# Banded attention's mask moved from TensorE to GpSimd, with unread products in TensorE's waits

## The chip, the cores and the metric

The kernel runs on the eight cores of one Trainium2 chip, each with its own copy of the program. The metric is the device time in microseconds of the slowest core. A TensorE product that nothing reads is called an unread product here; the kernel issues some of them while TensorE would wait. The granted clock is that of TensorE, as a share of 2.4 GHz.

## The reference

Four sequences of 1024 rows of 128 go through two layers. Layer 1 is `x + s * silu(g)` with two branches on the normalised rows. The s branch normalises again, adds a banded softmax attention (16 heads of 8, row r of a block of 128 sees keys r+1 to r+128 of the previous and its own block) and a chunked linear attention, then an MLP. The g branch is a ternary feed-forward network with its own normalisation. Layer 2 normalises, does causal attention with 16 heads of 64, and gates it with a feed-forward network whose inputs and weights are quantised to FP4 in blocks of 16.

```
scores = einsum(q, k) / sqrt(8)
band = (s >= r + 1) & (s <= r + W)
scores = where(mask, scores, -1e30)
attn = softmax(scores)
out = einsum(attn, v)
```

## The kernel before

Two cores share a sequence: both compute all of layer 1 for it, and each does half of the query blocks of layer 2. Every engine has its own queue, written out by hand; semaphores tie them together. TensorE runs in order, so what waits there holds all that is behind it.

The banded attention is 32 units (`NU`): 8 blocks of 128 rows, 4 units of 4 heads each. Float32 queries and keys, split into a high and a low part, are stacked 32 partitions to a head group by DMAs of SyncE's queue (`stack`, L426, issued at L429) in two chunks of columns; GpSimd zeroes the stacks first. The main loop of TensorE runs over k. `unit_scores(k)` (L1319) computes the scores of unit k with queries on the partitions, only so that VectorE finds the row maxima (`unit_max`, L999: a masked copy at L1008 and a reduction at L1009). After each fourth unit VectorE splits the maxima (`split_max`, L1012), TensorE transposes them (`transpose_max`, L1339) and ScalarE copies them out (L693). Seven units later (`LAG`), `unit_keys(k - 7)` (L1342) computes the scores again with keys on the partitions, starts them with the negative maxima and, since `MASK_ON_PE` is true (L149), ends them with two bf16 products of 512 columns (256 in the first block) that add -1e30 outside the band (L1364). ScalarE takes the exponential into one of four buffers `pt` (L687). `unit_values(k - 9)` (L1376) multiplies with the values, 16 products into bank 6 or 7, which ScalarE copies to `num`. Transposes of `num` (L1411) close the band. All products of the helper `mm` have its line, L1224; `turn` (L1226) issues unread products of ones, 128x128 by 256 columns in bf16.

The maxima and scores share three PSUM pairs in a ring: a unit's scores wait until the pair's earlier user has been read. In the first seven units there are only scores to compute: the pipeline fills.

GpSimd's queue before and in the band: memsets, the ternary weights (L498), and the masked queries of the linear attention (`mask_queries`, L534), three of which stand at units 12, 18 and 24 of a loop that issues nothing else, five behind it. After the band come the linear attention and the ternary network, the MLP, and the product of the layer 2 head weights (`G`, 32 products, from L1506 on). Then TensorE waits for VectorE's normalisation of layer 2's input (`center`, L871 to L880, with GpSimd's power at L485), transposes it (L1257), and computes the selected rows (16 products), the first head's projection (2) and its scores.

Of the kernel before, what the change touches and what calls it, by code (L numbers as in the profile page):

```python
# [32 lines left out]
P = 128  # L33
# [67 lines left out]
NU = 4 * T  # L101
LAG = 7
# [43 lines left out]
WN = 2 * 3 * P + FI  # L146
FP4_STEPS = 18
NSET = 5
MASK_ON_PE = True  # L149


def program(nc, x, head_w, wv_t, wo_t, wtab, vtab, rtab, ctab, w_gate, w_up, w_down, out):


    with ExitStack() as ctx:
# [3 lines left out]
        def sem(name):  # L159
            return ctx.enter_context(nc.semaphore(name))  # L160

        def sig(name, per_seq, before=0):
# [65 lines left out]
        q_hi, q_lo, k_hi, k_lo = (nc.alloc_sbuf_tensor_at(name, [P, L], F32R, offset=l1_at + 4 * L * k)  # L228
                                  for k, name in enumerate(("q_hi", "q_lo", "k_hi", "k_lo")))
# [9 lines left out]
        with ExitStack() as layer0:  # L239
            def sb0(name, shape, dt=F32):  # L240
# [8 lines left out]
            qst, kst = (nc.alloc_sbuf_tensor_at(name, [P, 4, L], F32R, offset=big_at + 16 * L * k)  # L249
                        for k, name in enumerate(("qst", "kst")))  # L250
# [51 lines left out]
        def bank(n):  # L302
            return pair[n // 2][:, n % 2, :]
# [24 lines left out]
        aug_set = sem("vaug_set")  # L328
        mex_zero = sem("mex_zeroed")
        split_hi = sem("split_hi")  # L330
        stack_in = [sem("stack_in0"), sem("stack_in1")]
        win_scores = sig("win_scores", NU)
        win_max = sig("win_max", NU)
        max_split = sig("max_split", T)
# [86 lines left out]
        @block.sync  # L421
        def _(sp):
            sp.dma_start(xs[:, :, :], x.rearrange("(t p) c -> p t c", p=P)).then_inc(x_in.sem, 16)
            sp.dma_start(wts[:, W_PA:W_N], wtab[:, W_PA:W_N]).then_inc(wts_in, 16)

            def stack(dst, src, piece, chunk):  # L426
                at = slice(2 * P * chunk, 2 * P if chunk == 0 else L)
                for g in range(4):
                    sp.dma_start(dst[piece:P:4, g, at].bitcast(F32), src[32 * g:32 * g + 32, at].bitcast(F32))\  # L429
                        .then_inc(stack_in[chunk], 16)  # L430

            sp.wait_ge(stack_zero, 2)
            for chunk in range(2):
                if chunk == 0:
                    sp.wait_ge(split_hi, 1)
                stack(qst, q_hi, 0, chunk)
                stack(qst, q_hi, 2, chunk)
                if chunk == 0:
                    sp.wait_ge(split_hi, 2)
                stack(kst, k_hi, 0, chunk)  # L440
                stack(kst, k_hi, 1, chunk)
                if chunk == 0:
                    drained(sp, 0, "qa")
                stack(qst, q_lo, 1, chunk)
                if chunk == 0:
                    drained(sp, 0, "ka")
                stack(kst, k_lo, 2, chunk)
            for chunk in range(2):
                sp.wait_ge(stack_in[chunk], 16 * 24)
            sp.wait_ge(*win_st(0, NU))  # L450
            sp.dma_start(hw[:, :, :, :], head_w).then_inc(hw_in, 16)
            sp.dma_start(wv[:, :], wv_t).then_inc(hw_in, 16)
            for k in range(2):
                sp.dma_start(wo[k * E1:(k + 1) * E1, :, :], wo_t).then_inc(hw_in, 16)

            sp.wait_ge(xb_ready.sem, 1)
            drained(sp, 0, "xnT")
            for k, w in enumerate((w_gate, w_up)):
                sp.dma_start(wnat[:, k, 0:2, :], w[0:2 * P, :].rearrange("(t p) c -> p t c", p=P)).then_inc(wstage_in, 16)
                sp.dma_start(wnat[0:FI - 2 * P, k, 2, :], w[2 * P:FI, :]).then_inc(wstage_in, 16)  # L460
            sp.dma_start(xn[:, 6:8, :].rearrange("p t c -> p (t c)"), w_down[:, 0:2 * P]).then_inc(wstage_in, 16)
            sp.dma_start(wdn_rest[:, :], w_down[:, 2 * P:FI]).then_inc(wstage_in, 16)
            sp.wait_ge(ready, 1)
            sp.dma_start(out.rearrange("(t p) c -> p t c", p=P), xdq).then_inc(stored.sem, 16)
            sp.wait_ge(*stored(0, 16))
# [756 lines left out]
        def _(pe):  # L1222
# [3 lines left out]
            def turn(n, o, start=True):  # L1226

                for _ in range(n):
                    mm(o, spin[:, 0:P], spin[:, 0:o.shape[1]], start=start, skip_group_check=True)
# [14 lines left out]
            for b in range(NB):  # L1244
# [52 lines left out]
                end(ins)  # L1297

                drained(pe, b, "kv")
                turn(32, bank(6)[:, 0:2 * P])  # L1300
                pe.wait_ge(set_a, 3)

                def ring_free(kind, i):
# [15 lines left out]
                def unit_scores(i):  # L1319

                    n = i // 4
                    ring_free("S", i)
                    if i == 0:
                        pe.wait_ge(stack_in[0], 16 * 24)
                    if n == 2 and i % 4 == 0:
                        pe.wait_ge(stack_in[1], 16 * 24)
                    o = unit_psum("S", i)
                    lo = 0 if n else P
                    for gi, si, g, rows in unit_pairs(i):
                        ins = mm(o[:, si, gi * 2 * P + lo:(gi + 1) * 2 * P], qst[rows, g, n * P:(n + 1) * P],  # L1330
                                 kst[rows, g, (n - 1) * P + lo:(n + 1) * P], start=(gi == 0), skip_group_check=True)
                    ins.then_inc(win_scores.sem, 1)
# [62 lines left out]
                for k in range(NU + LAG + 2):  # L1395
                    if k < NU:
                        unit_scores(k)
                    if 0 <= k - LAG < NU:
                        unit_keys(k - LAG)
                    if block_at(k) is not None:  # L1400
                        transpose_max(block_at(k))
                    if 0 <= k - LAG - 2 < NU:
                        unit_values(k - LAG - 2)
                for h in range(2):
                    if h == 0:
                        for i in range(NU - 3, NU):
                            pe.wait_ge(*win_exp(b, i + 1))
                    pe.wait_ge(*num_in(b, 4 * h + 4))
                    for n in range(4):
                        for k in range(2):  # L1410
                            ins = pe.transpose(flat(h)[:, (2 * n + k) * C:(2 * n + k + 1) * C], num[:, 4 * h + n, k, :],  # L1411
                                               ident)
                    ins.then_inc(num_tr.sem, 1)
# [73 lines left out]
                for t in range(T):  # L1487
                    for f in range(FB):
                        ins = mm(jtiles("ffn")[:, t, :], hidT[:, f, t * P:(t + 1) * P], wproj[:, f, :],
                                 start=(f == 0), stop=(f == FB - 1))  # L1490
# [16 lines left out]
                for n, at in enumerate((2, 3, 6, 7)):  # L1507
                    for k in range(4):
                        h = 4 * n + k
                        rows = slice(E1 * (h // 8), E1 * (h // 8) + E1)  # L1510
                        ins = mm(bank(at)[:, k * C:(k + 1) * C], hw[rows, h % 8, 0, :], hw[rows, h % 8, 1, :])
                    ins.then_inc(g_full, 1)
                pe.wait_ge(*xn_ready(b, 4))
                pe.wait_ge(g_ready, 4)
                transpose_tiles("x1T", xn)
# [178 lines left out]
                for t in range(TQ):  # L1694
                    for k in range(3):
                        n = min(P, FI - k * P)
# [52 lines left out]
```

## Time and profile before

| | us |
|---|---|
| median of 3 runs | 524.4 (523.64 to 525.34) |
| the profiled execution | 522.27 |
| its span, on the slowest core | 520.4 |
| TensorE products busy | 432.8 (83%) |
| VectorE busy | 302.9 (58%) |
| ScalarE busy | 231.7 (45%) |
| GpSimd busy | 189.3 (36%) |

The profile shows one execution on the slowest of the eight cores, core 6; the views of other cores come from the same execution. The chain that ended last is 56% TensorE, 18% VectorE, 12% GpSimd and 7% ScalarE. Times in the trace are from the span's start. In its rows PE is TensorE, DVE VectorE, ACT ScalarE and POOL GpSimd.

### The profile page before, as it was taken

What the parts mean: (1) busy time and instruction counts of PE and PEld (TensorE: products, weight loads), DVE (VectorE), ACT (ScalarE), POOL (GpSimd) and SP (SyncE); (2) the same over time, 40 slices, a digit from 0 to 9 for tenths busy, and PEclk for the clock granted to TensorE, in tenths of its full rate; (3) what the DMA queues carried; (4) which work ended last, traced back from release to release, by engine and by line L of the source; (5) the groups of instructions that cost most, each with busy time, mean ns of one, the idle gap of its engine ahead of it and who ended that gap; (6) DMA issues with size and microseconds to landing.
All of it is one profiled execution on the core that took longest, in us unless ns stands there. A gap on an engine that the chain in (4) does not pass through costs nothing.

```text
span 520.4 us, 7583 instructions; the slowest of 8 cores (499.5 to 520.4 us)
## 1 busy us (share of the span) xinstructions
PE 432.8 (83%) x3019; PEld 309.3 (59%) x3019; DVE 302.9 (58%) x519; ACT 231.7 (45%) x414; POOL 189.3 (36%) x124
## 2 busy tenths in 40 slices
PE   3797799999996744478882879998999899999986
PEld 2576566666671201037582558886877678777875
DVE  3373874355136666847835266665666666775653
ACT  0350132345433104016520346765778776655563
POOL 6691000000001100106985991395000895697000
PEclk9987555578888565668995699999999999999999
DMA  7014300000052000000000000000000000000000
GB/s 204 26 49 116 79 1 1 1 2 3 2 182 62 1 0 0 0 1 1 1 0 2 0 0 2 1 0 1 0 3 1 0 1 0 2 1 0 1 1 21
DMA packets 6130, 10.02 MB, mean 19 GB/s; under 512 B 1296, under 2 KB 4432, under 8 KB 5712
## 3 DMA queue, kind: packets, MB, share of 16 engines
q1 hardware_dynamic: 5520, 8.34, 5.9%
q10 hardware_dynamic: 576, 1.20, 0.8%
q8 instruction: 24, 0.39, 0.3%
q14 instruction: 10, 0.08, 0.1%
HBM read 6.13 MB, written 0.26 MB: 12 GB/s over the span
## 4 chain that ended last, share of the span: by engine, by line
PE 56%; DVE 18%; POOL 12%; ACT 7%; issue 5%; DMA 1%; POOLq 0%; DVEq 0%; ACTq 0%
PE pair L1224 48%; PE pair L1569 4%; POOL fp_w L599 3%; DVE probs L1063 2%; POOL fp_y L597 2%; DMA xs<-x 1%; ACT probs L758 1%; DVE red L1069 1%; POOL st L485 1%; DVE tmp L876 1%; PE pair L1339 1%; POOL fp_z L593 1%; ACT L758 1%; PE pair L1579 1%; POOL fp_z L591 1%
## 5 line engine op out<-in xcount | busy, mean ns | idle before, releaser
L1166 DVE TENSOR_TENSOR pt_lo<-pair,pt_hi 128x512 fp32r<-128x512 f32 x80 | 53.8, 689 | 41.1 <-ACT pt_hi L766 41.1
L766 ACT ACTIVATE pt_hi<-pair 128x512 fp32r<-128x512 f32 x80 | 46.1, 597 | 50.7 <-PE pair L1569 50.7
L1149 DVE TENSOR_REDUCE nm<-pair 128x1 f32<-128x1024 f32 (+1 forms) x64 | 52.3, 817 | 12.1 <-PE pair L1224 12.1
L758 ACT ACTIVATE probs<-pair,nm 128x1024 f32<-128x1024 f32 (+1 forms) x64 | 50.7, 793 | 8.5 <-DVE nm L1149 8.4
L1224 PE MATMUL pair<-pt_hi,vhl 128*128 128x256 f32 (+2 forms) x128 | 49.6, 404 | 2.6 <-DVE pt_lo L1166 2.6
L1224 PE MATMUL pair<-x_hi,y_hi 128*128 128x512 f32 x96 | 41.6, 433 | 9.9 <-DVE y_lo L1143 5.4
L687 ACT ACTIVATE probs<-pair 128x1024 f32<-128x1024 f32 x28 | 28.7, 1025 | 46.7 <-PE pair L1224 46.7
L534 POOL TENSOR_TENSOR x<-work,cst 128x512 f32<-128x512 f32 x3 | 3.1, 1040 | 125.6 <-PE pair L1224 125.6
L1569 PE MATMUL pair<-cst,probs 128*128 128x128 f32 x320 | 45.4, 272 | 0.9 <-DVE hh L1186 0.9
L599 POOL TENSOR_SCALAR fp_w<-fp_a 128x704 f32<-128x704 f32 (+2 forms) x20 | 43.2, 2162 | 1.8
L583 POOL TENSOR_TENSOR fp_a<-fp_a,qsc 128x704 f32<-128x704 f32 (+2 forms) x4 | 5.9, 1487 | 96.6 <-DVE qsc L900 55.0
L1224 PE MATMUL pair<-pt_lo,vhl 128*128 128x256 f32 (+2 forms) x128 | 40.6, 323 | 0.0
L1569 PEld LDWEIGHTS pair<-cst,probs 128*128 128x128 f32 x320 | 37.7, 140 | 2.2 <-issue 1.1
L1008 DVE COPY_PREDICATED pair<-cst,pair 128x512 f32<-128x512 int32 x28 | 19.4, 691 | 30.4 <-issue 30.3
L1224 PE MATMUL pair<-x_lo,y_hi 128*128 128x512 f32 x96 | 34.7, 361 | 0.0
L1224 PE MATMUL pair<-x_hi,y_lo 128*128 128x512 f32 x96 | 34.6, 361 | 0.0
L1224 PE MATMUL pair<-negm,ones_r 32*128 32x256 f32 (+1 forms) x128 | 29.6, 452 | 0.7 <-DVE wmax L1009 0.7
L1063 DVE TENSOR_TENSOR probs<-pair,cst 128x512 f32<-128x512 f32 x32 | 20.9, 673 | 15.5 <-PE pair L1224 15.5
L1224 PEld LDWEIGHTS pair<-pt_hi,vhl 128*128 128x128 f32 x128 | 24.4, 191 | 8.2 <-DVE pt_lo L1166 4.3
L1224 PE MATMUL pair<-qst,kst 32*128 32x128 f32 x240 | 27.9, 309 | 0.0
L1224 PEld LDWEIGHTS pair<-x_hi,y_hi 128*128 128x128 f32 x96 | 18.4, 191 | 15.5 <-ACT probs L758 5.3
L1224 PEld LDWEIGHTS pair<-qst,kst 32*128 32x128 f32 x240 | 27.4, 266 | 0.0
(268 smaller groups left out, 992.5 us busy)
## 6 DMA issues: line engine op xcount, KB each, us to landing
wts<-wtab SPq DMA_DIRECT2D x1, 1216.0 KB, 13.5
hw<-head_w SPq DMA_DIRECT2D x1, 1024.0 KB, 4.9
wo<-wo_t SPq DMA_DIRECT2D x2, 512.0 KB, 8.9
qst<-q_hi SPq DMA_DIRECT2D x8, 96.0 KB, 2.3
kst<-k_hi SPq DMA_DIRECT2D x8, 96.0 KB, 2.3
cst<-ctab ACTq DMA_DIRECT2D x1, 523.0 KB, 10.5
xs<-x SPq DMA_DIRECT2D x1, 512.0 KB, 7.4
wv<-wv_t SPq DMA_DIRECT2D x1, 512.0 KB, 6.0
```

The costliest lines, as they stand in the source:

```text
L583: flink(pool.tensor_tensor(b3(fa_), b3(fa_), scale(1), ALU.mult))
L597: flink(pool.tensor_tensor(fy_, fy_, fz1[:, 0:size], ALU.add))
L599: flink(pool.tensor_scalar((fz0 if n == 3 else fz1)[:, 0:size], fa_, op, None, ALU.is_gt))
L687: act.activation(p[:, :, :, :].rearrange("p a h q -> p (a h q)"), S.rearrange("p a h q -> p (a h q)"), ACT.Exp, scale=WIN_SCALE)\
L758: act.activation(pb[i % 2][:, P_AT[j]:P_AT[j] + WIDTH[j]], scores_of(j), ACT.Exp, bias=nm1[:, i % 2, j:j + 1], accum_out=dn1[:, i % 2, j:j ...
L766: act.activation(pt_hi[n % NPT][:, P:5 * P], t_bank(p, g), ACT.Copy).then_inc(t_hi, 1)
L1008: link(dve.copy_predicated(S[:, :, P:2 * P], bcm(cst[:, C_JGT:C_JGT + P].bitcast(I32), 4), before))
L1063: dve.tensor_tensor(am[s % 8][:, :, :], bank(s % 4).rearrange("p (j r) -> p j r", j=GH), bcm(cst[:, C_KLE:C_KLE + P], GH), ALU.mult).then_ ...
L1149: dve.tensor_reduce(nm1[:, i % 2, j:j + 1], scores_of(j), X, ALU.max, negate=True).then_inc(s_max, 1)
L1166: dve.tensor_tensor(pt_lo[n % NPT][:, P:5 * P], t_bank(p, g), pt_hi[n % NPT][:, P:5 * P], ALU.subtract).then_inc(t_lo, 1)
L1224: return pe.matmul(o, lhsT, rhs, start=start, stop=stop, **kw)
L1569: ins = pe.transpose(t_bank(p, g)[:, at:at + P], pb[p % 2][:, P_AT[j] + kb * P:P_AT[j] + (kb + 1) * P], ident)
```

## The change

GpSimd sets the probabilities outside the band to zero with one or two selects per unit, in place, and the products with the values wait for them; the two products that added -1e30 go. The 32 unread products before the band become 50 in five groups of ten, with the waits for the stacks, now on four semaphores, between the groups. In the loop, six unread products follow each of the first seven units, three each of the next four, and one each of the rest up to the last unit's second scores, the later ones into unused columns of the banks that hold the values' products. 64 unread products stand before the wait for layer 2's normalisation.

The branch that `MASK_ON_PE = False` turns on in GpSimd's queue is in the kernel already (L541 to L549), as is the wait for `win_cut` in `unit_values` (L1379).

```
--- before.py
+++ after.py
@@ -146,7 +146,7 @@
 WN = 2 * 3 * P + FI
 FP4_STEPS = 18
 NSET = 5
-MASK_ON_PE = True
+MASK_ON_PE = False
 
 
 def program(nc, x, head_w, wv_t, wo_t, wtab, vtab, rtab, ctab, w_gate, w_up, w_down, out):
@@ -328,7 +328,8 @@
         aug_set = sem("vaug_set")
         mex_zero = sem("mex_zeroed")
         split_hi = sem("split_hi")
-        stack_in = [sem("stack_in0"), sem("stack_in1")]
+        first_in = [sem(f"first_{name}_in") for name in ("q_hi", "k_hi", "q_lo", "k_lo")]
+        stack_in = sem("stack_in")
         win_scores = sig("win_scores", NU)
         win_max = sig("win_max", NU)
         max_split = sig("max_split", T)
@@ -423,30 +424,31 @@
             sp.dma_start(xs[:, :, :], x.rearrange("(t p) c -> p t c", p=P)).then_inc(x_in.sem, 16)
             sp.dma_start(wts[:, W_PA:W_N], wtab[:, W_PA:W_N]).then_inc(wts_in, 16)
 
-            def stack(dst, src, piece, chunk):
+            def stack(dst, src, piece, chunk, landed):
                 at = slice(2 * P * chunk, 2 * P if chunk == 0 else L)
                 for g in range(4):
                     sp.dma_start(dst[piece:P:4, g, at].bitcast(F32), src[32 * g:32 * g + 32, at].bitcast(F32))\
-                        .then_inc(stack_in[chunk], 16)
+                        .then_inc(landed, 16)
 
             sp.wait_ge(stack_zero, 2)
             for chunk in range(2):
                 if chunk == 0:
                     sp.wait_ge(split_hi, 1)
-                stack(qst, q_hi, 0, chunk)
-                stack(qst, q_hi, 2, chunk)
+                stack(qst, q_hi, 0, chunk, stack_in if chunk else first_in[0])
+                stack(qst, q_hi, 2, chunk, stack_in if chunk else first_in[0])
                 if chunk == 0:
                     sp.wait_ge(split_hi, 2)
-                stack(kst, k_hi, 0, chunk)
-                stack(kst, k_hi, 1, chunk)
+                stack(kst, k_hi, 0, chunk, stack_in if chunk else first_in[1])
+                stack(kst, k_hi, 1, chunk, stack_in if chunk else first_in[1])
                 if chunk == 0:
                     drained(sp, 0, "qa")
-                stack(qst, q_lo, 1, chunk)
+                stack(qst, q_lo, 1, chunk, stack_in if chunk else first_in[2])
                 if chunk == 0:
                     drained(sp, 0, "ka")
-                stack(kst, k_lo, 2, chunk)
-            for chunk in range(2):
-                sp.wait_ge(stack_in[chunk], 16 * 24)
+                stack(kst, k_lo, 2, chunk, stack_in if chunk else first_in[3])
+            for arrived, n in zip(first_in, (8, 8, 4, 4)):
+                sp.wait_ge(arrived, 16 * n)
+            sp.wait_ge(stack_in, 16 * 24)
             sp.wait_ge(*win_st(0, NU))
             sp.dma_start(hw[:, :, :, :], head_w).then_inc(hw_in, 16)
             sp.dma_start(wv[:, :], wv_t).then_inc(hw_in, 16)
@@ -1297,7 +1299,10 @@
                 end(ins)
 
                 drained(pe, b, "kv")
-                turn(32, bank(6)[:, 0:2 * P])
+                turn(10, bank(6)[:, 0:2 * P])
+                for arrived, n in zip(first_in, (8, 8, 4, 4)):
+                    pe.wait_ge(arrived, 16 * n)
+                    turn(10, bank(6)[:, 0:2 * P])
                 pe.wait_ge(set_a, 3)
 
                 def ring_free(kind, i):
@@ -1320,10 +1325,8 @@
 
                     n = i // 4
                     ring_free("S", i)
-                    if i == 0:
-                        pe.wait_ge(stack_in[0], 16 * 24)
                     if n == 2 and i % 4 == 0:
-                        pe.wait_ge(stack_in[1], 16 * 24)
+                        pe.wait_ge(stack_in, 16 * 24)
                     o = unit_psum("S", i)
                     lo = 0 if n else P
                     for gi, si, g, rows in unit_pairs(i):
@@ -1401,6 +1404,10 @@
                         transpose_max(block_at(k))
                     if 0 <= k - LAG - 2 < NU:
                         unit_values(k - LAG - 2)
+                    if k < LAG:
+                        turn(6, bank(6)[:, 0:2 * P])
+                    elif k < NU + LAG:
+                        turn(1 if k >= LAG + 4 else 3, bank(6 + (k - LAG) // 4 % 2)[:, 2 * P:4 * P], start=False)
                 for h in range(2):
                     if h == 0:
                         for i in range(NU - 3, NU):
@@ -1510,6 +1517,7 @@
                         rows = slice(E1 * (h // 8), E1 * (h // 8) + E1)
                         ins = mm(bank(at)[:, k * C:(k + 1) * C], hw[rows, h % 8, 0, :], hw[rows, h % 8, 1, :])
                     ins.then_inc(g_full, 1)
+                turn(64, bank(4)[:, 0:2 * P])
                 pe.wait_ge(*xn_ready(b, 4))
                 pe.wait_ge(g_ready, 4)
                 transpose_tiles("x1T", xn)
```

## Rows read from the trace of the kernel before

**Rows 1.** Cores: span and mean granted clock

```profile
core 0: 499.5 us, clock 0.902
...
core 6: 520.4 us, clock 0.843
```

**Rows 2.** Core 6 stretches: us; PE, PEld, DVE, ACT, POOL busy; PE clock, DMA share, GB/s

```profile
90.00:100.00 10.00, 10.00 (x96) 6.04 (x94) 3.85 (x8) 3.33 (x4) 0.00 (x0) 0.50 0.01 2
120.00:130.00 10.00, 10.00 (x151) 6.71 (x152) 5.81 (x14) 5.26 (x7) 0.00 (x0) 0.81 0.01 2
280.00:290.00 10.00, 6.65 (x25) 5.55 (x26) 3.69 (x3) 1.65 (x2) 9.16 (x11) 0.50 0.01 2
```

**Rows 3.** Chain of waits, core 6, band: start, us, what

```profile
92.24 13.87 PE pair L1224 x128
...
117.07 9.07 PE pair L1224 x128
...
149.36 2.26 PE pair L1411 x16
```

**Rows 4.** Chain of waits, core 0, band

```profile
96.04 0.44 PE pair L1339 x4
96.48 8.06 PE pair L1224 x130
```

**Rows 5.** Timeline, core 0, TensorE, the fill: start, us, what [idle before]

```profile
46.76 3.00 PE L1224 MATMUL pair<-spin 128*128 128x256 bf16 x26
...
53.00 0.50 PE L1224 MATMUL pair<-kst,qst 32*128 32x256 f32 x4 [0.91 <-DVE wmax L1009]
```

**Rows 6.** Timeline, core 0, end of a unit

```profile
101.97 0.61 PE L1224 MATMUL pair<-band_b,ident_b 128*128 128x512 bf16 x2
...
102.50 0.64 PE L1224 MATMUL pair<-probs,sumT 128*32 128x128 f32 x16
102.61 1.02 ACT L687 ACTIVATE probs<-pair 128x1024 f32<-128x1024 f32 x1 [0.99 <-PE pair L1224]
```

**Rows 7.** Timeline, core 6, a mask at half clock

```profile
86.88 1.03 PE L1224 MATMUL pair<-band_b,ident_b 128*128 128x512 bf16 x2
```

**Rows 8.** GpSimd's groups by form: op, shape, count, busy us, mean ns, idle before

```profile
L534 POOL TENSOR_TENSOR x<-work,cst 128x512 f32<-128x512 f32 x3 | 3.1, 1040 | 125.6 <-PE pair L1224 125.6
...
L498 POOL TENSOR_SCALAR linT<-wts,half 128x512 f32<-128x512 f32 x1 | 1.6, 1570 | 2.3 <-DVEq L934 2.3
...
L477 POOL MEMSET probs<- 128x512 f32 x1 | 0.5, 532 | 0.0
```

**Rows 9.** Chain of waits, core 6, the two normalisations

```profile
242.43 3.78 DVE tmp L876
...
275.47 1.24 DVE tmp L876
```

**Rows 10.** Timeline, core 6, the band's start

```profile
44.06 4.38 PE L1224 MATMUL pair<-spin 128*128 128x256 bf16 x32 [1.18 <-DVE tmp L977]
...
58.02 0.47 PE L1224 MATMUL pair<-negm,ones_r 32*128 32x128 f32 x2
```

**Rows 11.** Core 0, a stretch of the linear part: columns as rows 2

```profile
150.00:160.00 10.00, 6.62 (x32) 2.19 (x32) 7.03 (x12) 1.71 (x5) 2.08 (x2) 1.00 0.01 2
```

**Rows 12.** Timeline, core 6, start of layer 2: idle in brackets

```profile
281.28 1.97 PE L1257 MATMUL pair<-cst,xn 128*128 128x128 f32 x8 [8.87 <-DVE xn L1130]
```

**Rows 13.** Chain of waits, core 6, around the start of layer 2

```profile
250.79 1.11 PE pair L1257 x8
...
284.63 3.79 PE pair L1224 x16
...
289.10 2.09 PE pair L1224 x2
...
292.68 3.15 PE pair L1224 x7
...
308.05 1.78 PE pair L1224 x7
```

More of the change, by code:

```diff
@@ L148 @@
 NSET = 5
-MASK_ON_PE = True
+MASK_ON_PE = False
 def program(nc, x, head_w, wv_t, wo_t, wtab, vtab, rtab, ctab, w_gate, w_up, w_down, out):
@@ L330, in program @@
         split_hi = sem("split_hi")
-        stack_in = [sem("stack_in0"), sem("stack_in1")]
+        first_in = [sem(f"first_{name}_in") for name in ("q_hi", "k_hi", "q_lo", "k_lo")]
+        stack_in = sem("stack_in")
         win_scores = sig("win_scores", NU)
@@ L424, in _, with stack @@
             sp.dma_start(wts[:, W_PA:W_N], wtab[:, W_PA:W_N]).then_inc(wts_in, 16)
-            def stack(dst, src, piece, chunk):
+            def stack(dst, src, piece, chunk, landed):
                 at = slice(2 * P * chunk, 2 * P if chunk == 0 else L)
@@ L429, in stack @@
                     sp.dma_start(dst[piece:P:4, g, at].bitcast(F32), src[32 * g:32 * g + 32, at].bitcast(F32))\
-                        .then_inc(stack_in[chunk], 16)
+                        .then_inc(landed, 16)
             sp.wait_ge(stack_zero, 2)
@@ L435, in _ @@
                     sp.wait_ge(split_hi, 1)
-                stack(qst, q_hi, 0, chunk)
-                stack(qst, q_hi, 2, chunk)
+                stack(qst, q_hi, 0, chunk, stack_in if chunk else first_in[0])
+                stack(qst, q_hi, 2, chunk, stack_in if chunk else first_in[0])
                 if chunk == 0:
                     sp.wait_ge(split_hi, 2)
-                stack(kst, k_hi, 0, chunk)
-                stack(kst, k_hi, 1, chunk)
+                stack(kst, k_hi, 0, chunk, stack_in if chunk else first_in[1])
+                stack(kst, k_hi, 1, chunk, stack_in if chunk else first_in[1])
                 if chunk == 0:
                     drained(sp, 0, "qa")
-                stack(qst, q_lo, 1, chunk)
+                stack(qst, q_lo, 1, chunk, stack_in if chunk else first_in[2])
                 if chunk == 0:
                     drained(sp, 0, "ka")
-                stack(kst, k_lo, 2, chunk)
-            for chunk in range(2):
-                sp.wait_ge(stack_in[chunk], 16 * 24)
+                stack(kst, k_lo, 2, chunk, stack_in if chunk else first_in[3])
+            for arrived, n in zip(first_in, (8, 8, 4, 4)):
+                sp.wait_ge(arrived, 16 * n)
+            sp.wait_ge(stack_in, 16 * 24)
             sp.wait_ge(*win_st(0, NU))
@@ L1299, in _ @@
                 drained(pe, b, "kv")
-                turn(32, bank(6)[:, 0:2 * P])
+                turn(10, bank(6)[:, 0:2 * P])
+                for arrived, n in zip(first_in, (8, 8, 4, 4)):
+                    pe.wait_ge(arrived, 16 * n)
+                    turn(10, bank(6)[:, 0:2 * P])
                 pe.wait_ge(set_a, 3)
@@ L1322, in unit_scores @@
                     ring_free("S", i)
-                    if i == 0:
-                        pe.wait_ge(stack_in[0], 16 * 24)
                     if n == 2 and i % 4 == 0:
-                        pe.wait_ge(stack_in[1], 16 * 24)
+                        pe.wait_ge(stack_in, 16 * 24)
                     o = unit_psum("S", i)
@@ L1403, in _ @@
                         unit_values(k - LAG - 2)
+                    if k < LAG:
+                        turn(6, bank(6)[:, 0:2 * P])
+                    elif k < NU + LAG:
+                        turn(1 if k >= LAG + 4 else 3, bank(6 + (k - LAG) // 4 % 2)[:, 2 * P:4 * P], start=False)
                 for h in range(2):
@@ L1512, in _ @@
                     ins.then_inc(g_full, 1)
+                turn(64, bank(4)[:, 0:2 * P])
                 pe.wait_ge(*xn_ready(b, 4))
```

## The prediction

> **What bounds the kernel now.** I read the cores first, since the time is that of the slowest: 520.4 us on core 6 at a mean clock of 0.843, 499.5 on core 0 at 0.902 [rows 1]. The same program runs on both, so 21 us lie in the clock. Then the busy time by stretches, for where it is low: core 6 runs the banded attention at 0.50 (1.2 GHz, half of the full 2.4) and later at 0.81, with TensorE busy all the time; the restart of layer 2 is at 0.50 again [rows 2]. Then the chain of waits through the band: on core 6 it is TensorE nearly without a break, four units in 13.87 us at half clock and 9.07 at 0.81, and it reaches the transposes that close the band at 149.36 us [rows 3]; on core 0 at full clock four take 8.06 [rows 4]. The band is bound by TensorE, at a price the clock decides. The clock falls in the band's fill, where TensorE only computes scores and waits 0.91 us of each 1.4 for VectorE's maximum [rows 5].
>
> **The band's mask, taken off TensorE.** 64 bf16 products leave, two per unit. From the start of a unit's pair to the next instruction is 102.50 - 101.97 = 0.53 us at full clock [rows 6], for a busy time of 0.61; at half clock the pair is busy 1.03 [rows 7], so 0.95 on the path. A unit takes 8.06 / 4 = 2.01 at full [rows 4], 13.87 / 4 = 3.47 at half and 9.07 / 4 = 2.27 at 0.81 [rows 3]; the four transposes of every fourth unit add 0.44 / 4 = 0.11 at full [rows 4], about 0.2 at half. One unread product of 256 columns stands in for the pair: 3.00 / 26 = 0.115 at full [rows 5], twice that, 0.24, at half clock. So TensorE wants 2.01 + 0.11 - 0.53 + 0.12 = 1.71 us per unit at full, about 1.9 at 0.81, and 3.47 + 0.2 - 0.95 + 0.24 = 2.96 at half.
>
> **The band's mask, put on GpSimd.** It gets 60 selects of 128x512 in place, two for each of 28 units and one for each of the first four, and the probabilities' product now waits for them. No row has a select. Below, the nearest is GpSimd's memset of that size, 0.53 us; above, its one-input comparison with a scalar, 1.57; between them its two-input product, 1.04 [rows 8]. I take 1.04, because a select writes like the memset but also reads and compares, and the spread between 0.53 and 1.57 has it in the middle. That is 2 x 1.04 + 0.05 between instructions = 2.13 per unit, above TensorE's 1.71 and 1.9: GpSimd becomes the bound, and TensorE waits. The wait itself is not what costs: the product of a unit comes two units after its scores, 4.3 us at that pace, and ScalarE's 1.02 [rows 6], two selects and hand-overs take 3.4. Three query masks of the linear part, done at once before, now stand in GpSimd's queue between selects, at units 12, 18 and 24, and each holds the selects behind it back by 1.04 [rows 8]: 3.1 us in all. The other five wait for TensorE's linear part anyway. VectorE needs about 1.4 per unit for the maxima [rows 5] and a split of them each fourth, below 2.13.
>
> The trace shows a cost on the other side as well: VectorE's product of two SBUF tiles took 3.78 us with GpSimd at work and 1.24 at rest [rows 9]. Seven splits of the maxima have such a form; each could wait for a select, 7 us in all if none is covered. I count nothing, because TensorE has 0.4 us to spare in each unit when GpSimd is the bound. The Trainium skill (SBUF — State Buffer, "SBUF: two separate sides") says that GpSimd and a VectorE instruction with two SBUF inputs exclude each other for a whole instruction, which the pair of rows agrees with.
>
> The Trainium skill (GPSIMD Engine Reference, "Engine selection") calls GpSimd's one-input work roughly line-rate. By that a select would cost about what the memset does and the time would be that of the first rival below; the one-input comparison row speaks against it.
>
> **The fill.** 50 unread products replace 32 before the first scores. On core 6 the 32 took 4.38 us and the scores start right behind them, at 48.4 [rows 10], so 18 more cost 18 x 0.137 = 2.5. The waits between them are for the DMAs of the first stacked chunk, which did not hold the scores back before either, as these start right behind the products: nothing. SyncE issues the same DMAs and only waits on five semaphores for two before it goes on to the end of the band: nothing. Six products after each of the first seven scores are 6 x 0.115 = 0.69, with 0.50 for the scores 1.2 us, beside VectorE's 1.4 [rows 5]: hidden at full clock, and they fill the wait in which the clock fell. If it falls nonetheless, the scores take some 0.8 and the products 6 x 0.24 = 1.4, 2.2 against VectorE's 1.4, over seven scores 5 us more. Three in each of the next four are 0.35 us, under VectorE's pace.
>
> Will the clock stay up behind it? On core 0 it stayed at 1.00 through ten microseconds of the linear part with TensorE busy 6.62 of 10 [rows 11]. At 2.13 per unit TensorE is busy 1.71 of it, so once up it should stay.
>
> **The sum for core 6.** The fill lasts 58.02 - 48.4 = 9.6 us [rows 10] and starts at 48.4 + 2.5. The four light units go at VectorE's pace, 4 x 1.5 = 6.0; scores, exponential and hand-over of the next 2.2; 28 units x 2.13 and 3.1 for the query masks = 62.7; the last product and evacuation 1.1. That puts the closing transposes at 132.5 against 149.36: 16.9 less, and 0.4 more on the transposes themselves at a higher clock: 17.3.
>
> **The wait of layer 2.** TensorE idles 8.87 us before the transposes of the normalised rows [rows 12], and what follows runs at half clock [rows 2]. 64 products are 64 x 0.115 = 7.4 us at full and 9 at 0.81, about the gap. What they save: eight transposes 1.97 against 1.11 at full clock, and seven score products 3.15 against 1.78 for the next head; the 16 and the two products between, 3.79 and 2.09, are in the same stretch at half, so 1.9 and 1.0 come off [rows 13]. Together 0.9 + 1.9 + 1.0 + 1.4 = 5.2, all on the chain. With half clock during the 64 they would last 15 us and cost 6 instead.
>
> So core 6 goes to 520.4 - 17.3 - 5.2 = 497.9. Core 0's pace at full clock was 8.06 + 0.44 for four, 2.13 per unit, the same as the selects' [rows 4]; what its short stretch at half clock cost goes against the longer fill and the query masks, so it gains the 5.2 alone and ends near 494. The slowest stays near 498. The profiled execution took 522.27, 1.9 over its span: 499.8, against a median of 524.4, which is 2.1 above that execution: 501.9, rounded to **502**. By the select's price alone, from 0.95 to 1.15, the forecast's own range is 497 to 508.
>
> **Rivals.** *The select is cheap* (0.53): TensorE is the bound at 1.71 to 1.9, the query masks are hidden, and it is 3.1 and 28 x 0.23 to 0.42, 10 to 15 us, less: 487 to 492. For: it has one input. Against: the comparison. *The clock falls or never rises in part of the band on one core*, which is enough for the slowest: core 6 had the mask's products too, and TensorE busy throughout, and was still at 0.50 between 90 and 100 us [rows 2]; without them it has less work to show. Against: it has to fall first. Twelve units at 2.96 add 10, the fill 5: 508 to 520. All of the band at half adds 28 x 0.83 = 23, hides the query masks (3 less), the fill 5, the light units 5: 532. *GpSimd is slow*, the one that is slower: each 0.1 us of a select is 5.6 us of the band, so from 1.04 + 22.4 / 56 = 1.44 us on the kernel loses; at the comparison's 1.57 it is 532. *It does not do what it says*: if the clock in the fill and the wait is what it was and the mask's 0.53 goes only to a GpSimd wait, no change.
>
> **Numbers.** Forecast 0.42, cheap select 0.22, clock falls in part 0.18, GpSimd over 1.44 us 0.12, half clock throughout 0.04, no change 0.02. Nothing under 1.6 us (0.3%) can be told from no change here. Faster: the first three, less what of them ends above 522, 0.80. Same 0.04. Slower 0.16. The range from 484 to 520 leaves out the slow GpSimd, the half clock, no change and a little below: 0.19. Most of the chance is of one sign.
>
> **What would show it.** Selects in GpSimd's rows with a mean of 0.95 to 1.15 us; TensorE in the band waiting for them; the distance between two selects of a kind about 2.1; clock 1.00 or 0.81 in every stretch from the fill on, on every core; the closing transposes of the slowest core near 132; the transposes of layer 2 at 1.1 us. Wrong would be a select under 0.7 or over 1.4, a 0.50 in the band, or a layer 2 whose restart still takes 3.79 for its 16 products.

## The result, and the profile after

The change made the kernel slower: a median of 537.9 us (537.12 to 538.73, 4 runs) against 524.0 (520.04 to 525.34, 4 runs) of the kernel before beside it, a ratio of 1.034 with a 95% interval of 1.027 to 1.041. The forecast was 502, its range 484 to 520. The ratios given in this document compare only executions in which no die ran slow, while medians and ranges are of all executions. The profiled execution took 537.88 us, 1.8 over the span of its slowest core, core 2.

The cores of the changed kernel come first.

```profile
core 2: 536.1 us, clock 0.812
...
core 4: 524.1 us, clock 0.841
```

The whole chip is slower, not one unlucky core: the fastest core here is later than the slowest of before [rows 1], and no core has a mean clock above 0.841, where core 0 had 0.902. Then four stretches of core 2, with the columns of [rows 2].

```profile
50.00:60.00 10.00, 9.84 (x75) 6.80 (x73) 6.62 (x16) 0.00 (x0) 0.00 (x0) 0.81 0.51 138
60.00:70.00 10.00, 8.95 (x75) 6.19 (x76) 8.72 (x25) 2.99 (x5) 1.91 (x3) 0.70 0.01 2
...
90.00:100.00 10.00, 10.00 (x108) 7.24 (x111) 4.14 (x9) 4.02 (x5) 5.10 (x8) 0.50 0.01 2
...
140.00:150.00 10.00, 10.00 (x99) 7.39 (x99) 0.00 (x0) 3.67 (x4) 4.18 (x8) 0.50 0.01 2
```

The fill, at 50 to 60 us, does what it was meant to: 0.81 with TensorE busy 9.84 of 10, where core 6 of before was at 0.51. Then, between 66 and 68 us, the clock falls to 0.50 (1.2 GHz) and stays there until the band ends, near 160 us. The other seven cores do the same, with the fall between 60 and 75 us. Before, core 6 had come back to 0.81 by 110 us [rows 2, 3], and core 0 to 1.00 by 96 [rows 4]. TensorE is busy 10.00 of 10 in both, so busy time tells nothing of it; the clock column does. The chain of waits through the band of core 2 follows (lines L1226, L1342, L1418 and L1259 are L1224, L1339, L1411 and L1257 of before):

```profile
104.07 1.04 PE pair L1342 x4
105.11 11.31 PE pair L1226 x123
116.42 1.04 PE pair L1342 x4
...
157.36 0.64 POOL probs L547
158.00 0.59 POOL probs L549
...
159.72 3.15 PE pair L1418 x16
```

From one set of maxima's transposes to the next are 116.42 - 104.07 = 12.35 us for four units, 3.09 each: TensorE without a break. GpSimd enters the chain with the last unit's two selects alone. Before, core 6 took 13.87 for four units at half clock, and 9.07 at 0.81 [rows 3], both without their transposes. The transposes at half clock took 0.85:

```profile
91.38 0.85 PE pair L1339 x4
```

At 0.81 they took 0.53, so the same distance was 14.72 at half clock and 9.60 at 0.81. The unit did get cheaper at a given clock, and the clock was the lower one. The closing transposes start at 159.72 against 149.36, and themselves take 3.15 against 2.26.

GpSimd's groups show the selects, in the columns of [rows 8]:

```profile
L549 POOL TENSOR_SCALAR_AFFINE_SELECT probs<-probs 128x512 f32<-128x512 f32 x32 | 21.3, 666 | 34.3 <-ACT probs L686 34.3
L547 POOL TENSOR_SCALAR_AFFINE_SELECT probs<-probs 128x512 f32<-128x512 f32 x28 | 19.6, 701 | 45.5 <-ACT probs L689 45.5
```

And the timeline of core 2 has one unit's, with the idle time before in brackets:

```profile
102.39 0.64 POOL L547 TENSOR_SCALAR_AFFINE_SELECT probs<-probs 128x512 f32<-128x512 f32 x1 [1.60 <-ACT probs L689]
...
102.97 0.64 POOL L549 TENSOR_SCALAR_AFFINE_SELECT probs<-probs 128x512 f32<-128x512 f32 x1
```

A select takes 0.70 or 0.67 us where I took 1.04, and GpSimd sits idle 1.60 us before the pair, waiting for ScalarE's exponential.

Last, core 0's restart of layer 2, first the unread products in the timeline.

```profile
279.30 7.16 PE L1226 MATMUL pair<-spin 128*128 128x256 bf16 x64
```

The same in the chain of waits:

```profile
288.22 1.11 PE pair L1259 x8
...
290.70 3.80 PE pair L1226 x16
...
295.17 2.09 PE pair L1226 x2
...
298.75 3.15 PE pair L1226 x7
```

And in stretches, with the columns of [rows 2]:

```profile
280.00:290.00 10.00, 7.55 (x68) 6.41 (x65) 6.74 (x8) 0.00 (x0) 4.17 (x9) 0.97 0.00 0
290.00:300.00 10.00, 7.11 (x21) 5.08 (x22) 3.44 (x3) 3.53 (x4) 9.66 (x5) 0.50 0.00 0
```

The 64 unread products run at full clock and the eight transposes behind them take 1.11 instead of 1.98 [rows 12]. But the clock falls again during the next waits: 16 products still take 3.80, two 2.09 and seven 3.15, as in [rows 13]. 0.87 us came off, not 5.2. Six of the eight cores show this; on cores 6 and 7 the clock fell too (the 16 took 3.57 and 3.54), was back for the two (1.14), and was down again for the seven (3.15).

**Where the 15.7 us between the slowest spans came from.** Up to the closing transposes 10.4 (159.72 - 149.36). In the chain of waits the transposes of layer 2's rows start at 293.76 against 281.28, 12.5 later, so 2.1 more fell on the linear part, whose start was still at the low clock. At the first head's scores it is 304.28 against 292.68, 11.6, for the 0.87 gained. The other 4.1 come after that: the second head's scores still took 3.17 on core 2, where they took 1.78 in [rows 13]. Of the 10.4, 1.9 lie before the fill's first unread product (46.00 against 44.06 us), which is no effect that can be put to the change: on the eight cores of before it starts anywhere from 44.06 to 48.39. Then come 2.4 in the 50 products (6.74 against 4.38), 1.0 in the seven scores up to the first keys, and 5.1 in the band.

### The profile page after: what moved, and what is told of

It reads as the page before. It is cut to its first block, busy times and chain, and to the rows that moved or that the text cites. A ratio compares the mean times of both kernels' runs of the same rounds, so it can differ in the third digit from the quotient of the medians.

```text
span 536.1 us, 7846 instructions; the slowest of 8 cores (524.1 to 536.1 us)
## 1 busy us (share of the span) xinstructions
PE 459.9 (86%) x3119; PEld 335.8 (63%) x3119; DVE 306.9 (57%) x519; ACT 232.8 (43%) x414; POOL 227.6 (42%) x184
## 4 chain that ended last, share of the span: by engine, by line
PE 61%; DVE 17%; ACT 8%; POOL 5%; issue 5%; DMA 2%; ACTq 0%; DVEq 0%; POOLq 0%
PE pair L1226 52%; PE pair L1577 5%; DMA row<-rtab 2%; DVE probs L1065 2%; PE pair L1342 1%; ACT probs L760 1%; POOL fp_w L601 1%; DVE red L1071 1%; PE pair L1587 1%; ACT L760 1%; DVE tmp L878 1%; ACT pt_hi L768 1%; DVE probs L1047 1%; DVE pair L1010 1%; DVE work L1091 1%
## 5 line engine op out<-in xcount | busy, mean ns | idle before, releaser
L1226 PE MATMUL pair<-spin 128*128 128x256 bf16 x292 | 49.1, 315 | 10.4 <-DMA xs<-x 8.0
L1226 PE MATMUL pair<-pt_hi,vhl 128*128 128x256 f32 (+2 forms) x128 | 49.6, 404 | 2.6 <-DVE pt_lo L1168 2.6
L1226 PE MATMUL pair<-x_hi,y_hi 128*128 128x512 f32 x96 | 43.0, 448 | 9.9 <-DVE y_lo L1145 5.4
L1226 PEld LDWEIGHTS pair<-spin 128*128 128x128 bf16 x292 | 30.1, 107 | 28.5 <-issue 19.4
L1226 PE MATMUL pair<-pt_lo,vhl 128*128 128x256 f32 (+2 forms) x128 | 40.6, 323 | 0.0
L547 POOL TENSOR_SCALAR_AFFINE_SELECT probs<-probs 128x512 f32<-128x512 f32 x28 | 19.6, 701 | 45.5 <-ACT probs L689 45.5
L1226 PE MATMUL pair<-x_hi,y_lo 128*128 128x512 f32 x96 | 35.9, 374 | 0.0
L549 POOL TENSOR_SCALAR_AFFINE_SELECT probs<-probs 128x512 f32<-128x512 f32 x32 | 21.3, 666 | 34.3 <-ACT probs L686 34.3
L1226 PE MATMUL pair<-x_lo,y_hi 128*128 128x512 f32 x96 | 35.8, 373 | 0.0
L1226 PE MATMUL pair<-negm,ones_r 32*128 32x256 f32 (+1 forms) x128 | 34.1, 526 | 0.6 <-DVE wmax L1011 0.6
L1226 PEld LDWEIGHTS pair<-qst,kst 32*128 32x128 f32 x240 | 33.1, 324 | 0.0
L1226 PE MATMUL pair<-qst,kst 32*128 32x128 f32 x240 | 32.1, 356 | 0.0
```

Source lines behind the costliest of these rows:

```text
L547: pool.affine_select(p[:, :, 0, :], p[:, :, 0, :], pattern=[[0, 4], [-1, P]], base=-1, channel_multiplier=1, compare_op=ALU.is_ge, fill=ze ...
L549: pool.affine_select(p[:, :, 1, :], p[:, :, 1, :], pattern=[[0, 4], [1, P]], base=0, channel_multiplier=-1, compare_op=ALU.is_ge, fill=zer ...
L1226: return pe.matmul(o, lhsT, rhs, start=start, stop=stop, **kw)
```

## The experiments

Line numbers in the diffs are left out, and `...` marks code that is left out; the kernel that each starts from is named. A is the theory that the mask's two bf16 products per unit were what brought the clock back in the band, and that their removal leaves TensorE at 1.2 GHz; B is that GpSimd's selects hold the band back. The third theory is that what the change adds on TensorE, in the fill and in the units, holds the clock down or costs by itself.

**Mask back on TensorE.** From the changed kernel; all its unread products stay.

```
-MASK_ON_PE = False
+MASK_ON_PE = True
```

> The changed kernel with the band's mask back on TensorE; every unread product of the change stays. Theory A (taking the mask's full-height products away is what keeps the clock at 1.2 GHz for the whole band): with them back the clock returns to 1.00 or 0.81 within the band, at the latest about where the kernel before had it, and the closing transposes of the slowest core start at or before 150 us; time 505 to 523. Theory B (the selects or the wait for GpSimd lengthen the band): the band returns to the length of the kernel before plus about one unread product per unit. Theory C (the longer run of unread products ahead of the band upsets the clock): the band stays at 0.50 in spite of the mask, 3.09 + 0.95 - 0.0 = 4.0 us per unit, and the time is 555 or more.

Measured: 525.7 us (522.56 to 528.33, 5 runs) against 523.7 (509.31 to 524.29, 7 runs) of the kernel before. Its cores:

```profile
core 0: 507.4 us, clock 0.917
...
core 7: 523.6 us, clock 0.867
```

A stretch of the band on core 0:

```profile
90.00:100.00 10.00, 10.00 (x166) 6.48 (x165) 6.41 (x15) 5.61 (x7) 0.00 (x0) 1.00 0.01 2
```

The same stretch on core 7:

```profile
90.00:100.00 10.00, 10.00 (x140) 6.21 (x136) 5.81 (x14) 4.31 (x6) 0.00 (x0) 0.81 0.01 2
```

The chain of waits of core 0, with the closing transposes last:

```profile
96.60 0.44 PE pair L1342 x4
97.04 8.70 PE pair L1226 x132
...
137.08 1.90 PE pair L1418 x16
```

And that of core 7:

```profile
102.27 10.02 PE pair L1226 x132
...
148.44 2.25 PE pair L1418 x16
```

With the mask's products back, no core has a ten-microsecond stretch at 0.50 in the band; three cores dip to it for some 3 us between 65 and 72 us. A holds for the clock, and the third theory falls as a statement on the clock: every product that the change added is still there. Why it is no faster than before all the same stands in the two chains: cores 4 to 7 are at 0.81, and there four units take 10.55 with their transposes (0.53), against 9.07 + 0.5 before; at full clock it is 9.14 against 8.06 + 0.44 = 8.50 [rows 4]. One unread product per unit so costs 0.16 us on the path at 1.00 and 0.24 at 0.81, which eats what the filled start won: seven times 0.95 us at 0.81, with 2.4 for the longer row ahead, is an estimated 9. The time itself, 525.7, lies above the 505 to 523 that I expected by A, because this price was not in it.

**Mask moved, nothing added.** From the kernel before.

```
-MASK_ON_PE = True
+MASK_ON_PE = False
```

> The kernel before with the mask alone moved to GpSimd, no unread product added. Theory A: the clock falls in the fill as before and then never rises in the band; a unit at half clock costs 3.47 + 0.2 - 0.95 = 2.7 us, 32 units some 88 us from the first keys at 58 us, so the closing transposes near 146 to 149 us; the time is 518 to 528, near that of the kernel before, and the difference between this and the changed kernel is the price of the unread products at half clock: 28 x 0.24 + 12 x 0.24 + 2.5 + the layer 2 part. Theory B (GpSimd is the bound): the band is as long as in the changed kernel, since the selects are the same. If instead the clock rises without the mask's products, the band is shorter than 75 us and the time below 510.

Measured: 524.4 us (523.67 to 525.15, 4 runs) against 523.7 (509.31 to 524.29, 7 runs). The medians are the same, but one of the seven runs of before took 509.31 and none of these four came near it, so the removal gained nothing and may have cost something. A stretch of core 4:

```profile
90.00:100.00 10.00, 10.00 (x129) 7.87 (x130) 5.14 (x14) 4.05 (x5) 5.90 (x9) 0.50 0.01 2
```

Its chain of waits:

```profile
99.96 1.04 PE pair L1339 x4
101.01 10.00 PE pair L1224 x119
...
150.06 3.61 PE pair L1411 x16
```

The clock is 0.50 through the band on all cores with nothing but the mask moved, so it is the move that pins it; the next experiment rules out the selects as the reason. The mean clocks of the other executions agree: the highest of any core in these four is 0.838, the lowest in the seven of before is 0.840. Four units take 11.04 us, 2.76 each; I had worked out 2.96 with an unread product of 0.24, 2.72 without. The closing transposes come at 150.06, beside 149.36 of before: on the slowest cores, what is saved per unit just about pays for the clock that is lost.

**The changed kernel without any select.** GpSimd neither waits for the exponential nor selects, and TensorE waits for the exponential itself; the kernel leaves the band's mask out altogether.

```
-                    if not MASK_ON_PE:
+                    if False:
                         pool.wait_ge(*win_exp(b, i + 1))
...
-                    if MASK_ON_PE:
+                    if True:
                         pe.wait_ge(*win_exp(b, i + 1))
```

> The changed kernel without the 60 selects and with the values' product waiting for the exponential alone; this leaves the band's mask out of the computation altogether. Theory A (clock): GpSimd was never late, four units still take 12.35 us at 0.50, the time is 536 to 538, less only the 1.3 us of the last unit's selects. Theory B (GpSimd's selects or the wait for them lengthen the band): the band gets shorter by 5 us or more.

Measured: 537.0 us (534.46 to 537.91, 4 runs) against 520.8 (511.56 to 526.02, 23 runs), ratio 1.031 (1.022 to 1.041). The chain of core 0:

```profile
104.32 1.05 PE pair L1342 x4
105.37 11.31 PE pair L1226 x122
...
159.54 2.26 PE pair L1418 x16
```

11.31 between transposes, the very number of the changed kernel, and nearly the same closing time (159.72). At this pace GpSimd's 60 selects cost nothing that can be seen, and the clock is at 0.50 without them as well. B falls.

**The changed kernel without the products in its units.** The six in each of the first seven stay.

```
-                    elif k < NU + LAG:
-                        turn(1 if k >= LAG + 4 else 3, ...)
```

> The changed kernel without its 40 unread products behind units 7 to 38; mask on GpSimd, fill and layer 2 products stay. Theory A: the clock falls behind the fill and stays at 0.50, four units 11.04 us as with the mask moved alone, so the band is 28 x 0.33 = 9 us and some 4 us for the first blocks shorter than in the changed kernel: 524 to 528. If the clock now holds, four units take under 7.5 us and the time is below 505.

Measured: 530.4 us (527.57 to 534.94, 4 runs) against 520.8. The chain of core 0:

```profile
101.67 10.00 PE pair L1226 x119
```

Half clock again, and the pace of the mask moved alone. Set beside the 11.31 above, the one unread product of each unit costs (11.31 - 10.00) / 4 = 0.33 us at half clock, above the 0.24 of its own rate, and does nothing for the clock.

**More unread products per unit.** If one isn't enough, do more bring the clock back? From the changed kernel, first four in every unit behind the first seven, then, on another chip, two and three, with six behind each of the loop's turns 7 to 10 (counted from 0).

```
-                        turn(1 if k >= LAG + 4 else 3, ...)
+                        turn(4, ...)
```

> The changed kernel with four unread products of 256 columns per unit in place of one (or three): as many columns as the mask's products had. Theory A: the clock comes back as it does with the mask, so the band is like that of the kernel before or shorter, time 505 to 525. If only the mask's own products, or luck, raised the clock, the band stays at 0.50 and gets 28 x 3 x 0.24 = 20 us longer: 558.

> The changed kernel with six unread products in the first eleven units and two per unit after them. If a unit's products have to match the mask's 1024 columns, the clock is 0.50 in the band and four units take 11.04 + 4 x (0.33 + 0.24) = 13.3 us: 545. If two with more of them early are enough, it holds: four units about 7.2 at 1.00: 500 to 510.

> As the one before with three per unit after the first eleven. If the clock holds, four units take about 8.0 us at 1.00 and 9.1 at 0.81, closing transposes at 133 to 143: 508 to 518. If it falls and stays, 14.1 us for four: 552.

Measured: four, 527.9 us (527.5 to 528.26, 4 runs) against 523.7; two, 536.0 (531.65 to 539.61, 4 runs) against 519.6 (509.71 to 525.55, 11 runs), ratio 1.029 (1.018 to 1.040); three, 540.1 (532.05 to 543.06, 6 runs), ratio 1.036 (1.025 to 1.048). The stretch from 90 to 100 us with four per unit, on core 3:

```profile
90.00:100.00 10.00, 10.00 (x170) 7.58 (x168) 7.61 (x19) 5.61 (x9) 6.12 (x11) 1.00 0.01 2
```

With four, on core 6:

```profile
90.00:100.00 10.00, 10.00 (x96) 7.05 (x94) 3.15 (x8) 2.98 (x4) 4.44 (x7) 0.50 0.00 0
```

With two, on core 0:

```profile
90.00:100.00 10.00, 10.00 (x166) 7.55 (x162) 7.67 (x19) 6.07 (x9) 7.24 (x12) 1.00 0.02 4
```

With two, on core 1:

```profile
90.00:100.00 10.00, 10.00 (x110) 6.84 (x108) 4.14 (x9) 3.67 (x4) 4.50 (x8) 0.50 0.00 0
```

The same program, in the same stretch, at either level. With four, core 3 is at half clock for some 3 us near 59 us and then at full clock to the end of its band; it spans 503.1 us, 12 to 23 less than the others, which spend one to four sets of four units at half clock. With two, core 1 falls at about 81 us and stays at half clock to the end of its band (533.8 us) while core 0 has 507.3. So unread products can do what the mask's did, but not on every core, and the slowest counts. None of the three times fits either case of its expectation, since the cores of one chip fell into both. More products did not make the clock surer: three came out no better than two, though in its profiled execution four cores (1, 3, 4 and 5) stay at 0.81 through the whole band while cores 6 and 7 spend some 25 us of it at half clock.

The cores that kept the clock also show what the move is worth there. Core 3 with four:

```profile
91.67 7.95 PE pair L1226 x136
```

Core 0 with two:

```profile
99.61 0.59 PE pair L1342 x4
100.20 7.51 PE pair L1226 x132
```

With the transposes, 0.59 in both, four units take 8.54 us with four unread products each and 8.10 with two, against the 8.50 of before [rows 4]. Unread products in the number that held the clock on some cores cost about what the mask's products had.

**The fill alone.** From the kernel before, mask on TensorE: six unread products in each of the first seven units.

```
+                    if k < LAG:
+                        turn(6, bank(6)[:, 0:2 * P])
```

> The kernel before with one part of the change: six unread products after each of the first seven units. Mask on TensorE, 32 products ahead, none in later units, none ahead of layer 2. Theory A (the mask's products hold the clock, the fill's products only bridge the fill): the clock stays at 1.00 or 0.81 through the band on all cores, four units take 8.5 us at 1.00 or 9.6 at 0.81 from the first block on, closing transposes at 132 to 142 us; the slowest core is one at 0.81: 514 to 520 us against 523.7, faster. Rival (the products in the later units are needed for that too): the clock falls to 0.50 within two or three blocks on several cores, and the time is 520 to 525 as before.

Measured: 516.7 us (509.86 to 539.44, 12 runs) against 520.8 (511.56 to 526.02, 23 runs), ratio 0.991 (0.983 to 0.999). Two stretches of core 0:

```profile
60.00:70.00 10.00, 10.00 (x77) 6.79 (x78) 6.96 (x20) 2.39 (x4) 0.00 (x0) 0.50 0.03 9
...
90.00:100.00 10.00, 10.00 (x166) 6.79 (x168) 6.99 (x17) 5.33 (x8) 0.00 (x0) 1.00 0.01 2
```

The time lies in the 514 to 520 that I expected, but not for the reason given: that was a clock that stays up on all cores, and it did not. The fill keeps the clock for most of its seven units, but it falls once more as the first light units with keys come, on every core, between 55 and 66 us; the case I had as the rival described the clock better, and its time, 520 to 525, worse. What the mask's products then bring, and the changed kernel lacked, is the second row: core 0 is back at 1.00, and all eight are at 1.00 or 0.81 again by 84 us. The chain of core 0:

```profile
97.72 8.05 PE pair L1224 x130
```

With 0.44 for the transposes, that is four units in 8.49. About 1% faster, and the interval ends just under 1.

**Layer 2's 64 products alone**, from the kernel before, and **the whole restart filled**: 10, 6 and 12 more in the three waits that follow.

```
                     ins.then_inc(g_full, 1)
+                turn(64, bank(4)[:, 0:2 * P])
```

> The kernel before with only the 64 unread products ahead of layer 2's normalisation. By the trace of the changed kernel they save the 0.87 us of the transposes and the 16 products behind still take 3.79: 1 us less than before, within noise. The prediction had 5.2 us less.

```
+                turn(10, bank(6)[:, 0:2 * P])
                 drained(pe, b, "x1T")
...
                 ins.then_inc(xq_full, 1)
+                turn(6, bank(4)[:, 0:2 * P])
...
                 proj_y(0)
+                turn(12, bank(5)[:, 0:2 * P])
```

> The kernel before with the 64 unread products ahead of layer 2 and 28 more in the three waits behind them: 10 after the transposes, 6 after the 16 products, 12 after the first projection. If the clock fell there because those waits were empty, the 16 products take 1.9 instead of 3.79 us and the first scores 1.8 instead of 3.15, and from the transposes to the first scores' end it is 4 us less on every core. If the clock falls at a time that the fillers do not move, the 16 products still take 3.79. In the time 4 us hardly show against the band's spread between runs; the trace decides.

Measured: the 64 alone 523.4 us (518.99 to 528.77, 5 runs) against 523.7, nothing that can be told; on every core its restart is the changed kernel's, 1.11, 3.80, 2.09, 3.15. The filled restart 518.9 (506.85 to 532.67, 10 runs) against 520.8, unclear in the median, but plain in the chain of core 0:

```profile
265.54 1.11 PE pair L1257 x8
...
268.02 2.71 PE pair L1224 x22
...
270.76 1.14 PE pair L1224 x2
...
273.39 1.76 PE pair L1224 x7
```

The same on all eight cores. The 22 are the 16 products and six unread ones, in 2.71 us where the 16 alone took 3.80. From the transposes' start to the end of the first seven scores it is 9.6 us, against 14.55 in [rows 13] (281.28 to 295.83). This is the 5 us that I had forecast, at the cost of the 64 and 28 more products in places where TensorE waited anyway.

**Mask kept, both fillings.** From the kernel before: six in the first seven units, three in the next eight, and the filled restart.

```
+                    if k < LAG:
+                        turn(6, bank(6)[:, 0:2 * P])
+                    elif k < LAG + 8:
+                        turn(3, bank(6 + (k - LAG) // 4 % 2)[:, 2 * P:4 * P], start=False)
```

> The kernel before (mask on TensorE, 32 products ahead) with six unread products in each of the first seven units, three in each of the next eight, none later, and the filled restart of layer 2 (64 and 10, 6, 12). Theory A: the clock holds at 1.00 or 0.81 from the fill to the end of the band on nearly all cores, because from the ninth block's units on the mask's products are there and before it the unread ones; four units 8.5 or 9.6 us; closing transposes at 131 to 141 us; layer 2's restart 5 us shorter: 505 to 514 us, faster than both. Rival (the clock falls at the first keys whatever stands there, as with the fill's products alone): 0.50 in two blocks, 511 to 516, which is the fill alone less the restart's 5.

Measured: 515.7 us (512.35 to 519.79, 8 runs) against 519.6 (509.71 to 525.55, 11 runs), 0.7% by the medians, with ranges that overlap and no interval: not shown to be faster, no further below its neighbour than the fill alone, and a little above what I had expected. The cores:

```profile
core 4: 491.9 us, clock 0.950
...
core 6: 510.5 us, clock 0.890
```

Two stretches of core 6:

```profile
60.00:70.00 10.00, 9.68 (x104) 6.63 (x101) 7.97 (x23) 3.01 (x6) 0.00 (x0) 0.81 0.01 2
90.00:100.00 10.00, 10.00 (x149) 6.64 (x147) 6.18 (x16) 4.86 (x6) 0.00 (x0) 0.81 0.01 2
```

From the fill to the band's end seven cores never fall to half clock, and core 1 does for some 3 us, from about 59 to 62 us. Cores 0 to 5 are otherwise at 1.00 and start the closing transposes at 126.8 to 131.7 us, cores 6 and 7 at 0.81 start them at 138.0 and 140.3, and those two set the time. What is left is the step between 1.00 and 0.81, and nothing tried here moved that.

## Why the prediction was wrong

**What bounds the kernel**: right. TensorE's chain through the band at a price set by the clock is what the time followed in every kernel.

**The mask off TensorE**: 0.95 less per unit at half clock held: from transposes to transposes core 6 of before takes 13.87 + 0.85 = 14.72 for four units, the kernel with only the mask moved 11.04, which is 0.92 per unit. The 0.53 at full clock is not tested: in no run did a core keep that clock without products in the mask's place. The unread product was mis-sized, 0.33 for my 0.24 at half and 0.16 for 0.115 at full: I took its rate in a row of its kind and not what it adds between other products. That those overlap more when it is not there is my reading of it, and no run tests it. The sum of the two, 3.09 for my 2.96.

**The select's price**: wrong, at 0.70 and 0.67 us for 1.04. GpSimd was not the bound, the query masks cost nothing that can be seen, and the second step of VectorE's splits, which I left at nothing, took 0.23 us on average against 0.19 before: 0.3 us in all eight. The Trainium skill (GPSIMD Engine Reference, "Engine selection") calls one-input work there roughly line-rate; against the memset's 0.53 of the same size this trace is nearer to that than my figure was. This error went the other way: a cheaper select should have made the kernel faster still.

**The fill**: +2.4 for the 50 products, as worked out (2.5), and the clock did stay up through the first scores. The seven scores took 1.0 more than I allowed.

**"Once up it should stay"**: this is the step that failed, and it alone turns the sign. I had rested it on a stretch of the linear part at 1.00 with TensorE busy 6.62 of 10 [rows 11], that is, on busy time. The rows in front of me spoke against it: the stretch 280 to 290 of core 6 is busy 6.65 of 10, the same share, at 0.50, and the band is busy 10.00 of 10 at 0.50 [rows 2]. In the next ten microseconds after the stretch of rows 11 the mean clock of core 0 is 0.80. I gave this weight only for a core whose clock had fallen first. It did fall, on every core, between 60 and 75 us; and once down, in this kernel it never rose within the band. At 12.35 for four units instead of the 8.5 (2.13 each) of the forecast, seven such periods are 27 us, which is the distance from the forecast's 132 to 159.72 for the closing transposes. Without these 27 us the measured 537.9 would be an estimated 511, faster than before. The rival of half clock throughout, priced at 532, is nearest to what came, though it also had 5 us for a fill at half clock, which did not come, and kept layer 2's 5.2; it had a chance of 0.04.

**Layer 2**: the 0.87 on the transposes came; the 4.3 behind them did not, by the same step: the clock did not stay up. The gap before the transposes was filled and the three waits after them were not. With those filled, the 5 us came.

**Not settled.** The mask's products and an unread one differ in operands (-1e30 and an identity against ones), in how many columns they have, and in where they stand; the runs show that the first bring the clock back and one of the second does not, not which of these matters. Nor is it shown why with two to four unread products some cores hold the clock and others don't, or why some cores are at 0.81 where their neighbours in the same program are at 1.00. Kernels with the mask on TensorE scatter by 6 to 30 us from run to run, so that the filled restart and the last kernel stay unclear against the kernel before.

## What to carry to other kernels

Before taking products away from a TensorE-bound loop, ask what the granted clock of that loop hangs on: a busy share of 10.00 at clock 0.50 shows that being busy is not enough to raise it, and cheaper units at half the rate can be dearer. Try such a removal by itself, on all cores, and read the clock column by stretches first. Where waits are filled to keep the clock, fill each one up to the work that is to be fast; with the three short gaps of layer 2 left open, all but 0.87 of the 5 us was lost.

## What the runs showed of the hardware

- TensorE was granted 0.50 for some 80 to 100 us on end while busy 10.00 of 10, on all eight cores, in the four kernels without the mask's products in the band and with at most one unread product per unit in most of it. With the mask's products the clock came back within the band: on core 0 of before by 84 us, on core 6 by 110.
- After 64 unread products at full clock, the clock was down again by 290.70 us of core 0, 1.4 us after the eight transposes that followed them had ended.
- GpSimd's select in place on 128x512 float32 took 0.67 to 0.70 us, between its memset (0.53) and its two-input product (1.04). Four units took 12.35 us on TensorE at half clock with the selects and without them.
- An unread product of 128x128 by 256 columns cost 0.115 us in a row of its kind at 1.00, but 0.16 at 1.00, 0.24 at 0.81 and 0.33 at 0.50 between the small products of a unit.
